# Chunk 0 of x and the qkv weights loaded in two parts each; VectorE's first stages and all engine lists laid out anew

### What does this kernel compute?

```python
mod = (_silu(L0_c) @ L0_wmod).reshape(L0_c.shape[0], 6, 1, -1)
sa, ca, ga, sb, cb, gb = (mod[:, n] for n in range(6))      # ga, gb are then clamped away from 0
h = _layernorm(x) * (1 + ca) + sa
x = x + ga * attention(h, Wq, Wk, Wv, Wo)                   # causal, rotary
h = _layernorm(x) * (1 + cb) + sb
x = x + gb * ffn(h, Wg, bg, Wt, bt, W1, b1, W2, b2)
# attention: k = rope(h Wk'), v = h Wv', q = rope(h Wq'), softmax(q k' / sqrt(128)) v, times Wo'
# ffn: gates = thresholded softmax over 8 experts; sum over e of gate_e * (gelu(h W1_e + b1_e) W2_e + b2_e)
```

### Which lines change?

The first chunk of x arrives as two loads of two tiles, with a semaphore each, and is turned in two halves; the qkv weights arrive as keys-and-values (`w_kv`) and queries (`w_q`). The loads have a new order. On VectorE, the centring of the weights (`wc`, two parts), the columns of the shift (`SA`) and the copy of one row (`srow`) were fixed code ahead of the list and are now stages of it. The fills go from 6 and 12 to 9 and 8. All lists have a new order, those of the later stages too.

```diff
-FIRST_FILL, SECOND_FILL = 6, 12
+FIRST_FILL, SECOND_FILL = 9, 8
...
 LOADS = [
-    ("ident",), ("CA",), ("wqkv",), ("SA",), ("x", 0), ("x", 1), ("wo",), ("wga",), ("mask",), ("b2",),
-    ("bgt",), ("x", 2), ("wgt",), ("angles", 0), ("modB",), ("angles", 1), ("angles", 2), ("x", 3), ("b1",),
...
+    ("ident",), ("CA",), ("wqkv", 0), ("x", 0, 0), ("x", 0, 1), ("wqkv", 1), ("SA",), ("angles", 0), ("x", 1),
+    ("b1",), ("wo",), ("mask",), ("x", 2), ("x", 3), ("wgt",), ("bgt",), ("wga",), ("angles", 1), ("angles", 2),
...
 PE_ORDER = [
-    ("wmean", 0), ("wmean", 1), ("XT", 0), ("proj", 0, 0), ("proj", 0, 1), ("proj", 0, 2), ("wbias",),
-    ("XT", 1), ("XT", 2), ("proj", 1, 0), ("proj", 1, 1), ("proj", 1, 2), ("proj", 2, 0), ("QT", 0), ("XT", 3),
...
+    ("XT", 0, 0), ("wmean", 0), ("XT", 0, 1), ("wmean", 1), ("proj", 0, 0), ("proj", 0, 1), ("proj", 0, 2),
+    ("wbias",), ("XT", 1), ("XT", 2), ("proj", 1, 0), ("XT", 3), ("proj", 1, 1), ("proj", 1, 2), ("proj", 2, 0),
...
 ACT_ORDER = [
-    ("XT", 0), ("root", 0), ("proj", 0, 0), ("proj", 0, 1), ("root", 1), ("proj", 0, 2), ("wbias",), ("XT", 1),
...
+    ("XT", 0, 0), ("XT", 0, 1), ("root", 0), ("proj", 0, 0), ("root", 1), ("proj", 0, 1), ("proj", 0, 2),
...
 DVE_ORDER = [
-    ("stats", 0), ("scales", 0), ("consts",), ("stats", 1), ("silu",), ("scales", 1), ("stats", 2),
-    ("queries", 0), ("ropeQ", 0), ("scales", 2), ("queries", 1), ("stats", 3), ("QT", 0), ("KT", 0),
...
+    ("stats", 0), ("wc", 0), ("silu",), ("wc", 1), ("SA",), ("scales", 0), ("stats", 1), ("srow",),
+    ("scales", 1), ("consts",), ("stats", 2), ("queries", 0), ("ropeQ", 0), ("scales", 2), ("queries", 1),
...
                     elif kind == "XT":
-                        c = stage[1]
+                        c, tiles = stage[1], range(GROUP) if stage[1] else range(stage[2] * 2, stage[2] * 2 + 2)
...
-                        pe.wait_ge(l_xtok[c], 16)
-                        if c >= 2:
-                            pe.wait_ge(act_xT, KD * (c - 1))
+                        pe.wait_ge(l_xtok[c] if c else l_x0[stage[2]], 16)
+                        part = turned(c) // KD - 1 if c else stage[2]
+                        if part >= 2:
+                            pe.wait_ge(act_xT, KD * (part - 1))
...
+                def shift_columns():
+
+                    dve.wait_ge(l_sa, 16)
+                    sa = modA_cols[:, MOD_A[SA], :]
+                    columns_of(SA, sa, wmodA_raw, MOD_A[SA], s_row_ps, products)
+                    nc.vector.tensor_copy(sa_rows[:], sa.unsqueeze(2).broadcast_to([P, KD, P])).then_inc(dve_sa, 1)
+
+                def centred_weights(n):
+                    if n == 0:
+                        dve.wait_ge(dve_caq, 1)
+                    dve.wait_ge(pe_wmean, n + 1)
+                    scale, cols, w = ((CA, slice(0, KV), w_kv), (CAQ, slice(KV, QKV), w_q))[n]
+                    for k in range(KD):
+                        nc.vector.scalar_tensor_tensor(w_centred[:, k, cols], w[:, k, :], mod_cols[:, scale, k:k + 1],
+                                                       mm_bank(("wmean", n))[:, cols], ALU.mult,
+                                                       ALU.subtract).then_inc(dve_wc, 1)
+
                 def statistics(c):
-                    dve.wait_ge(l_xtok[c], 16)
+                    if c:
+                        dve.wait_ge(l_xtok[c], 16)
                     for r in range(GROUP):
+                        if c == 0 and r % 2 == 0:
+                            dve.wait_ge(l_x0[r // 2], 16)
                         last = nc.vector.bn_stats(stats[:, r, :], x_tok[:, c, r, :])
...
-                nc.vector.tensor_copy(s_row[:], s_row_ps).then_inc(dve_srow, 1)
-                dve.wait_ge(l_sa, 16)
-                columns_of(SA, sa, wmodA_raw, MOD_A[SA], s_row_ps, products)
-                nc.vector.tensor_copy(sa_rows[:], sa.unsqueeze(2).broadcast_to([P, KD, P])).then_inc(dve_sa, 1)
-                dve.wait_ge(dve_sa, 1)
...
```

More of the change, by code:

```diff
@@ L93 @@
 LOADS = [
-    ("ident",), ("CA",), ("wqkv",), ("SA",), ("x", 0), ("x", 1), ("wo",), ("wga",), ("mask",), ("b2",),
-    ("bgt",), ("x", 2), ("wgt",), ("angles", 0), ("modB",), ("angles", 1), ("angles", 2), ("x", 3), ("b1",),
-    ("angles", 3), ("weights", 0), ("weights", 1), ("weights", 2), ("weights", 3), ("weights", 4),
-    ("weights", 5), ("weights", 6), ("weights", 7), ("weights", 8), ("weights", 9), ("gates",), ("rows", 0),
-    ("rows", 1), ("weights", 10), ("weights", 11), ("rows", 2), ("rows", 3), ("weights", 12),
+    ("ident",), ("CA",), ("wqkv", 0), ("x", 0, 0), ("x", 0, 1), ("wqkv", 1), ("SA",), ("angles", 0), ("x", 1),
@@ L99 @@
+    ("b1",), ("wo",), ("mask",), ("x", 2), ("x", 3), ("wgt",), ("bgt",), ("wga",), ("angles", 1), ("angles", 2),
+    ("modB",), ("angles", 3), ("weights", 0), ("weights", 1), ("weights", 2), ("weights", 3), ("weights", 4),
+    ("b2",), ("weights", 5), ("weights", 6), ("weights", 7), ("weights", 8), ("gates",), ("weights", 9),
+    ("rows", 0), ("weights", 10), ("rows", 1), ("weights", 11), ("weights", 12), ("rows", 2), ("rows", 3),
 ]
 PE_ORDER = [
-    ("wmean", 0), ("wmean", 1), ("XT", 0), ("proj", 0, 0), ("proj", 0, 1), ("proj", 0, 2), ("wbias",),
[13 rows of a table removed]
@@ L116 @@
[L116 to L120, removed]
@@ L121 @@
-    ("up", 25),
+    ("XT", 0, 0), ("wmean", 0), ("XT", 0, 1), ("wmean", 1), ("proj", 0, 0), ("proj", 0, 1), ("proj", 0, 2),
+    ("wbias",), ("XT", 1), ("XT", 2), ("proj", 1, 0), ("XT", 3), ("proj", 1, 1), ("proj", 1, 2), ("proj", 2, 0),
[12 rows of a table added]
+    ("down", 3), ("up", 6), ("up", 7), ("LNT", 3), ("down", 4), ("down", 5), ("down", 6), ("up", 8), ("up", 9),
+    ("up", 10), ("up", 11), ("down", 7), ("down", 8), ("down", 9), ("up", 12), ("down", 10), ("up", 13),
+    ("up", 14), ("down", 11), ("down", 12), ("up", 15), ("up", 16), ("down", 13), ("up", 17), ("up", 18),
@@ L122 @@
+    ("logits",), ("down", 14), ("up", 19), ("down", 15), ("down", 16), ("up", 20), ("down", 17), ("down", 18),
+    ("gT",), ("down", 19), ("up", 21), ("up", 22), ("down", 20), ("down", 21), ("up", 23), ("up", 24),
+    ("down", 22), ("up", 25), ("down", 23),
 ]
 ACT_ORDER = [
-    ("XT", 0), ("root", 0), ("proj", 0, 0), ("proj", 0, 1), ("root", 1), ("proj", 0, 2), ("wbias",), ("XT", 1),
-    ("root", 2), ("proj", 1, 0), ("proj", 1, 1), ("XT", 2), ("proj", 1, 2), ("QT", 0), ("proj", 2, 0),
[7 rows of a table removed]
-    ("hidden", 2), ("LNT", 2), ("O", 3), ("hidden", 3), ("hidden", 4), ("hidden", 5), ("hidden", 6), ("LNT", 3),
@@ L135 @@
[L135 to L138, removed]
+    ("XT", 0, 0), ("XT", 0, 1), ("root", 0), ("proj", 0, 0), ("root", 1), ("proj", 0, 1), ("proj", 0, 2),
+    ("wbias",), ("XT", 1), ("proj", 1, 0), ("XT", 2), ("root", 2), ("XT", 3), ("proj", 1, 1), ("proj", 1, 2),
[7 rows of a table added]
@@ L139 @@
+    ("LNT", 2), ("T", 3, 7), ("O", 3), ("x1T", 2), ("hidden", 2), ("hidden", 3), ("hidden", 4), ("hidden", 5),
+    ("hidden", 6), ("LNT", 3), ("hidden", 7), ("hidden", 8), ("hidden", 9), ("hidden", 10), ("x1T", 3),
+    ("hidden", 11), ("hidden", 12), ("hidden", 13), ("hidden", 14), ("hidden", 15), ("hidden", 16),
+    ("hidden", 17), ("hidden", 18), ("gexp",), ("hidden", 19), ("hidden", 20), ("hidden", 21), ("hidden", 22),
+    ("hidden", 23), ("hidden", 24), ("hidden", 25),
 ]
 DVE_ORDER = [
-    ("stats", 0), ("scales", 0), ("consts",), ("stats", 1), ("silu",), ("scales", 1), ("stats", 2),
@@ new lines @@
+    ("hidden", 0), ("hidden", 1), ("split", 3), ("O", 3), ("hidden", 2), ("Y", 3), ("hidden", 3), ("norm", 3),
+    ("hidden", 4), ("hidden", 5), ("low", 2), ("hidden", 6), ("low", 3), ("hidden", 7), ("hidden", 8),
+    ("hidden", 9), ("hidden", 10), ("hidden", 11), ("split", 4), ("hidden", 12), ("hidden", 13), ("split", 5),
+    ("split", 6), ("hidden", 14), ("hidden", 15), ("hidden", 16), ("hidden", 17), ("most",), ("hidden", 18),
+    ("shares",), ("split", 7), ("hidden", 19), ("gates",), ("hidden", 20), ("gT",), ("split", 8),
@@ L158 @@
+    ("hidden", 21), ("gb",), ("hidden", 22), ("split", 9), ("hidden", 23), ("evict", 0, 0), ("hidden", 24),
+    ("evict", 0, 1), ("split", 10), ("hidden", 25),
 ]
 POOL_ORDER = [
-    ("ropeK", 0), ("ropeK", 1), ("ropeK", 2), ("wo",), ("ropeK", 3), ("own", 0), ("own", 1), ("split", 0),
-    ("own", 2), ("split", 1), ("split", 2), ("split", 3), ("own", 3), ("split", 4), ("split", 5), ("split", 6),
-    ("split", 7), ("split", 8), ("split", 9), ("split", 10),
+    ("ropeK", 0), ("ropeK", 1), ("ropeK", 2), ("wo",), ("ropeK", 3), ("own", 0), ("own", 1), ("own", 2),
@@ L164 @@
+    ("split", 0), ("own", 3), ("split", 1), ("split", 2), ("split", 3), ("split", 4), ("split", 5),
+    ("split", 6), ("split", 7), ("split", 8), ("split", 9), ("split", 10),
 ]
@@ L215, in block_on_core @@
             x_tok = sb("x_tok", [P, CHUNKS, GROUP, D])
-            wqkv_raw, w_centred = sb("wqkv_raw", [P, KD, QKV]), sb("w_centred", [P, KD, QKV])
```

(90 more changed lines are left out.)

### Where does the old version spend its time?

How to read it: one execution, slowest core, us unless ns; L and a number is a source line. 1 busy time by engine, 2 the same in 40 slices (tenths; PEclk the granted TensorE clock), 3 DMA queues, 4 the chain that set the end, 5 groups by cost and what they waited for, 6 DMA issues and landing times.

```text
span 270.8 us, 3919 instructions; the slowest of 8 cores (269.8 to 270.8 us)
## 1 busy us (share of the span) xinstructions
PE 263.8 (97%) x1357; PEld 222.8 (82%) x1357; DVE 184.1 (68%) x413; ACT 136.5 (50%) x259; POOL 136.0 (50%) x106
## 2 busy tenths in 40 slices
PE   6999999999999999999999999999999999999994
PEld 6856777888898999987888888888888888888884
DVE  2668869899749555669858647738747836854745
ACT  2136456655886577457344444454545453535350
POOL 0008771743035402645638756765845863884700
PEclk9999999999999999999999999999999999999999
DMA  5997000022220500252673488242233224222002
GB/s 95 301 216 265 1 0 1 2 85 73 77 77 2 157 0 2 79 157 81 99 215 145 108 144 153 74 151 77 77 123 111 77 79 147 89 77 77 2 0 77
DMA packets 10227, 25.58 MB, mean 94 GB/s; under 512 B 2624, under 2 KB 3040, under 8 KB 10208
## 3 DMA queue, kind: packets, MB, share of 16 engines
q1 hardware_dynamic: 10208, 25.34, 33.9%
HBM read 24.79 MB, written 0.54 MB: 94 GB/s over the span
## 4 chain that ended last, share of the span: by engine, by line
PE 89%; DMA 4%; DVE 3%; SPq 2%; issue 1%; ACT 0%; DVEq 0%
PE bank L458 11%; PE bank L459 11%; PE bank L460 11%; PE bank L486 11%; PE bank L487 11%; PE bank L488 11%; PE bank L634 6%; DMA probs_odd<-mask_dram 4%; PE bank L569 4%; PE bank L619 3%; PE bank L601 2%; PE bank L602 2%; PE bank L603 2%; DVE stats L876 1%; PE bank L605 1%
## 5 line engine op out<-in xcount | busy, mean ns | idle before, releaser
L1041 DVE TENSOR_TENSOR h_lo<-g_sb,h_hi 128x512 fp32r<-128x512 f32 (+1 forms) x72 | 68.8, 965 | 51.3 <-ACT h_hi L783 50.6
L780 ACT ACTIVATE g_sb<-bank,b_cols 128x512 f32<-128x512 f32 (+1 forms) x72 | 46.3, 643 | 86.0 <-PE bank L460 85.8
L1231 POOL TENSOR_TENSOR w_lo<-w_raw,w_hi 128x512 fp32r<-128x512 f32 x32 | 42.7, 1333 | 87.6 <-DVE w_hi L1051 87.6
L486 PE MATMUL bank<-h_hi,w_hi 128*128 128x512 f32 (+1 forms) x152 | 54.3, 357 | 0.0
L487 PE MATMUL bank<-h_hi,w_lo 128*128 128x512 f32 (+1 forms) x152 | 54.0, 355 | 0.0
L488 PE MATMUL bank<-h_lo,w_hi 128*128 128x512 f32 (+1 forms) x152 | 54.0, 355 | 0.0
L458 PE MATMUL bank<-h_hi,w_hi 128*128 128x512 f32 (+1 forms) x144 | 53.5, 371 | 0.0
L459 PE MATMUL bank<-h_lo,w_hi 128*128 128x512 f32 (+1 forms) x144 | 52.7, 366 | 0.0
L460 PE MATMUL bank<-h_hi,w_lo 128*128 128x512 f32 (+1 forms) x144 | 52.6, 365 | 0.0
L1232 POOL TENSOR_TENSOR w_lo<-w_raw,w_hi 128x512 fp32r<-128x512 f32 x32 | 47.1, 1473 | 0.0
L783 ACT ACTIVATE h_hi<-bank,b_cols 128x512 fp32r<-128x512 f32 (+1 forms) x72 | 45.8, 636 | 0.0
(11 more groups left out here) (174 smaller groups left out, 336.5 us busy)
## 6 DMA issues: line engine op xcount, KB each, us to landing
w_raw<-w_dram SPq DMA_DIRECT2D x32, 512.0 KB, 3.9
x_tok<-x_dram SPq DMA_DIRECT2D x4, 512.0 KB, 10.5
g_rows<-gates_scratch SPq DMA_DIRECT2D x8, 256.0 KB, 5.7
angles<-angles_dram SPq DMA_DIRECT2D x4, 256.0 KB, 9.1
wmodB_raw<-wmodB_dram SPq DMA_DIRECT2D x1, 768.0 KB, 7.8
wmodA_raw<-wmodA_dram SPq DMA_DIRECT2D x2, 256.0 KB, 5.8
wqkv_raw<-wqkvT_dram SPq DMA_DIRECT2D x1, 512.0 KB, 6.9
wo_raw<-woT_dram SPq DMA_DIRECT2D x1, 256.0 KB, 12.0
```

Source lines behind the costliest of these rows:

```text
L486: nc.tensor.matmul(y, hi, h_hi[:, ring, tokens], start=(f == 0), stop=False)
L780: nc.scalar.activation(g_sb[:, u % G_RING, tokens], source, ACT.Gelu_apprx_tanh, bias=bias).then_inc(act_g, 1)
L1041: nc.vector.tensor_tensor(h_lo[:, u % H_RING, tokens], g_sb[:, u % G_RING, tokens], h_hi[:, u % H_RING, tokens].bitcast(F32), ALU.subtract ...
L1231: nc.gpsimd.tensor_tensor(w1_lo[:, slot], w1_raw[:, raw], w1_hi[:, slot].bitcast(F32), ALU.subtract)
```

### How fast was the old version?

| what | before |
| --- | --- |
| time, median of 3 runs | 272.7 us (272.28 to 273.21) |
| the profiled execution's own time | 272.55 us |
| its span, slowest core | 270.8 us (cores 269.8 to 270.8) |
| PE busy | 263.8 us (97%) |
| PEld (weight loads) busy | 222.8 us |
| DVE busy | 184.1 us |
| ACT busy | 136.5 us |
| POOL busy | 136.0 us |
| chain that ended last | PE 89%, DMA 4%, DVE 3%, SyncE's queue 2% |
| granted TensorE clock | 0.997 to 1.0 on all cores |

### What was predicted before the run?

TensorE, busy for 97% of the span, was taken to bound the kernel. The first product starting 1.5 us sooner, with nothing for the later lists, gave 272.7 - 1.5 = 271.2 us, range 270.1 to 272.5 us.

### Faster or slower?

New time over old: 0.9943, so faster.

The changed kernel takes 271.0 us (median of 14 runs, 270.48 to 272.89) against 272.58 us for the kernel before in the same rounds: a ratio of 0.9943, 95% interval 0.9926 to 0.9961, so 1.6 us or 0.6% faster. Its profiled execution took 271.38 us, with a span of 269.8 us on the slowest core (268.2 to 269.8).

The account below looks back on a forecast made before the run.

Parts of the forecast that it names:

- TensorE free near 9.2 us, from two thirds of 4.42 us: Matmuls on zeros at the start: eight fills instead of twelve take about 2.95 us instead of 4.42 us, freeing TensorE.
- Landing of the halves near 9.0 and 10.2 us, from bytes ahead in the queue: First chunk's loads: halves land when equally many bytes did before, near 9.0 us and 9.97 us, the latter put at 10.2.
- The product waits for the second half, its statistics and the first part of the centring, until 12.5 us: VectorE's statistics and variance end at 11.6 us, half the centring at 12.4; product starts about 12.5 instead of 13.98 us.
- The second part of the centring near 13.6 us, the scales near 15.6 us, in time: VectorE behind the first product: centring ends before its product is due, shift's columns and scales in time for the eviction.
- What the product gains reaches the end; the later lists are only reordered and get nothing: After the first product: TensorE's list runs nearly without a gap, so the 1.5 us gained should reach the end.
- The way to the other side, 273.7 us: Statistics wait for a late second half, attention makes TensorE wait for VectorE; 2.5 us lost later. Slower: 0.10.

### Why was the prediction right?

The forecast was 271.2 us (270.1 to 272.5) and the time is 271.0 us, down from 272.6 us. The side, the size, the place (the first 14 us) and the path there were right. **The main cause: the first product of x with the centred weights starts at 11.3 us instead of 13.9 us (median of the cores), and 12.7 us instead of 14.4 us on the latest core, while TensorE is busy nearly all the time behind it.** Two parts of the change bring it. The other division of the matmuls on zeros frees TensorE at 7.9 us instead of 10.6 us, and before, the product followed 3.3 us behind that end on seven of eight cores: with 6 and 12 fills in the changed kernel the product starts at 12.5 us, and with 9 and 8 fills in the old kernel it moved to 12.9 us and the time from 272.5 to 272.06 us (ratio 0.9987, 0.9972 to 1.0001). Turning the first chunk in halves hides the turning and the copy of the first half behind the second half's load: in a variant that kept halves and fills but had loads, column means and VectorE's stages in the old order, making TensorE wait for the whole chunk moved the product from 11.5 to 12.2 us and the median of the cores at full clock (mean granted clock of at least 0.996; all times "per core" below are this median) from 268.8 to 269.7 us. Several terms of the sum were wrong, and that the total came out so close is luck: they cancel.

- **TensorE free near 9.2 us, from two thirds of 4.42 us.** Mis-sized: the median is 7.9 us. The matmuls on zeros also became shorter, 1.95 to 2.6 us for 16 instructions. With the first batch back at 6, which leaves TensorE idle before the row's matmuls, they took 3.47 to 3.62 us and the product started at 12.2 us.
- **Landing of the halves near 9.0 and 10.2 us, from bytes ahead in the queue.** Mis-sized, and the largest error in front: VectorE had the first half at 7.6 to 8.7 us on seven cores (9.27 us on the eighth), and the second at 8.66 to 9.05 us on the three cores where its statistics waited for it.
- **The product waits for the second half, its statistics and the first part of the centring, until 12.5 us.** The path was right and only its start was late. On seven of eight cores the product starts 0.15 us after that part of the centring, and from the second half to the centring's end it is 2.2 us, as forecast (10.2 to 12.4 us). The product starts at 11.0 to 12.3 us there. On the slowest core of the profiled execution the centring was done at 10.84 us and the product started at 12.72 us, near the forecast for another reason: the queries' weights landed at 11.7 us, and their column means stand ahead of the product in TensorE's list. So the gain in front was 2.6 us in the median, not 1.5 us.
- **The second part of the centring near 13.6 us, the scales near 15.6 us, in time.** On that core they ended at 13.79 us and 15.28 us, and TensorE did not wait for them.
- **The order in front.** With loads, means and VectorE's stages in the old order, but halves and fills kept, the kernel took 271.27 us, and 268.8 us per core instead of 268.7 us. The new order brings the second half of x some 2 us sooner and puts 2.2 us of VectorE's work behind it, so it is worth next to nothing.
- **What the product gains reaches the end; the later lists are only reordered and get nothing.** This step failed. The later lists give back about 0.6 us: 247.6 us instead of 246.9 us from the first product to the last start of the experts' first layer. With the old later lists and one copy moved, the kernel took 270.17 us, and 268.0 us per core instead of 268.7 us. Nor does the median's gain reach the slowest core: there the product went from 13.98 to 12.72 us and the span from 270.8 to 269.8 us. The lists can't stay wholly as they were either: without that move the first scores wait 2.3 us for the copy of the fourth chunk, which the halves have shifted into the scores' banks.
- **The way to the other side, 273.7 us,** named a late second half and VectorE in the attention stage. The first did not come. The second came small, as waits of 0.6 us for rotated queries and 0.3 us for an emptied bank (ScalarE).

What stays open: the parts do not add up exactly (0.5 us per core for the fills alone, 0.9 us for the halves, 0.1 us for the order in front, minus 0.7 us for the later lists, is 0.8 us against 1.2 us measured), and I have not tried the halves in the old kernel with its own fills. The product's starts come from one execution of each kernel, and two of these were late ones: the median of their cores was 270.35 us against 269.9 us over all executions of the kernel before, and 269.45 us against 269.1 us with the first batch back at 6. So 13.9 us and 12.2 us may each be some 0.4 us above the usual start.

### What carries over to other kernels?

When a load, a turning and a copy stand one after the other ahead of the first real matmul, cut the load in two so that only the last half's turning is left behind the landing; it moved the product from 1.8 us to 0.5 us behind the landing where nothing else stood between them. In the changed kernel statistics and centring do, and it is 2.2 us again. So before a load is moved ahead, count the work that moves behind it. Then look at what the cut does to the rotation of banks, because a stage 20 us later may now share a bank with something else (2.3 us here). Read the start of the first real product on all cores and not on one, and test a new order of stages in parts: of this change the fills and the halves paid, the new order in front did nothing, and the later one cost 0.6 to 0.7 us.

### What did the runs show of the hardware that I had not expected?

**A shorter first batch and idle time behind it lengthen the next batch's matmuls, with the granted clock at 1.00.** With a first batch of 12 instructions and 0.61 to 1.23 us of idle time ahead of the row's matmuls, 16 instructions took 3.47 to 3.62 us on all eight cores (0.22 us each). With a first batch of 18 and at most 0.27 us of idle time they took 1.95 us on four cores (0.12 us each) and 2.17 to 2.60 us on the others. Idle time does not always do it: in three kernels with first batches of 12, on 4 of the 22 cores with 0.5 to 1.6 us of idle time the next 24 instructions took 2.84 us (0.12 us each), and on one of the four that idle time was the longest of all, 1.59 us. The granted clock reads 1.00 throughout; the factor of 1.9 would fit the step between 1.2 and 2.4 GHz. The Trainium skill ("TensorE: Matmul & The Clock Gate", "What's actually happening") says that "the default state is throttled, and activity releases the throttle", and the trace agrees in that first batches start at the slow rate (2.93 us for 12 instructions, 0.24 us each).

**A granted clock of 0.81 from 16 to 18 us on.** With fills of 6 and 12 in the changed kernel it came on 42 of 48 core executions, lasted until 176 to 180 us, and made 292.76 us of some 271. On core 0 TensorE had had no idle time from 5 us up to the fall. With the changed kernel's front and the old lists behind the first chunk's stages it came on 44 of 64, there after 1.5 us of idle time in the first 10 us and 0.5 us from 10 to 16 us (core 2):

```profile
0.00:10.00 10.00, 8.49 (x50) 1.00 0.74 174
10.00:16.00 6.00, 5.51 (x22) 1.00 1.01 320
16.00:18.00 2.00, 2.00 (x13) 0.96 0.81 207
18.00:22.00 4.00, 4.00 (x24) 0.81 0.63 200
```

The same kernel with one copy moved at 26.5 us never fell in 48 core executions, and the changed kernel, with the same work on TensorE up to 20 us, never in 112. The kernel before fell on 2 of 136, 0 of 136 and 28 of 136 core executions in three sets of runs. So the first 16 us of the program alone do not decide it, and what does stays open. The same page of the Trainium skill (in "Seeing it yourself") describes a peak-current limiter that takes a whole die to 13/16 of 2.4 GHz, 81.2 %, once three of its cores run dense matmuls. The level agrees with the 0.81 here. The rest does not. In all 38 executions of the changed kernel and of its variants with the front's order back, with 6 and 8 fills, and with the old later lists and the moved copy, no core of either die fell to 0.81, with TensorE busy some 97% of the span. Cores fell in pairs (0 and 1, 2 and 3, and so on), and with fills of 6 and 12 there were executions in which one pair of a die stayed at full clock while the other fell. And the clock came back at 176 to 180 us while TensorE stayed 100% busy; with the new later lists alone it was still 0.81 at 190 us on core 0. The measurement decides.

**The level of one half.** In the run with the later lists alone, after TensorE had stood still from 24 to 26 us and longer, the granted clock was 0.50, the 1.2 GHz level, from 28 to 30 us on core 0. A shorter stop was enough with the new front and the old later lists: after the 2.35 us wait, which ended at 33.1 us, it was 0.50 from 34 to 36 us on core 1, and 1.00 again from 38 us on.
